# Lead-in by token halves: first stacks loaded by halves from two queues, the first pair's maxima used per query half, features from rounded halves

## The chip, the cores and the metric

One core of one Trainium2 chip runs the kernel. The metric is device time in microseconds (us) from launch to end.

## The reference

A post-norm transformer layer on 1024 tokens of width 256, in float32: an attention with 16 heads of 16 columns, then a gated feed-forward of width 1024 with 2:4 sparsity.

```python
q, k, v = heads(x @ Wq.T), heads(x @ Wk.T), heads(x @ Wv.T)
scores = q k^T / sqrt(hd)                                   # causal mask
std_out = softmax(masked scores) v, heads joined, @ Wo.T
diff = x - splat_positions                                  # per head, 8 splats
gauss = exp(-0.5 * sum(diff * diff) / scales ** 2)
dirp = tanh(diff . dirn)
splat_attn = (amp*qg) kg^T + directional_strength * (amp*qg*qd) (kg*kd)^T
gsa_out = the same with scores + position_sensitivity * splat_attn
attn = (1 - blend) * std_out + blend * gsa_out
x = layernorm(x + attn)
h = silu(x @ w_gate) * (x @ w_up)      # keep the 2 largest of each 4 by magnitude
x = layernorm(x + h @ w_down)
```

## The kernel before, in words

Each engine runs its own instructions in order; semaphores tie them together. TensorE (PE) multiplies, ScalarE (ACT) takes exponentials and copies, VectorE (DVE) reduces and subtracts, GpSimd (POOL) masks and issues some DMAs, SyncE (SP) issues the others. Where full float32 precision is wanted, a float32 matrix is cut into a rounded half and the rest (`_hi` and `_lo`, type float32r), and three products replace the one (`three`, L699 to L701).

**Lead-in.** `A_USES` is a list of uses of PSUM banks: transposes of tokens (`xt`, two tiles of 128 tokens each) and of weights (`wt`), projections of q and k (`proj, c, w, hf`: head half c, w=0 for q and 1 for k, token half hf), the transposed splat parameters (`bt`), and the features `gauss` and `dirp` (L758 to L762). `A_FIRST` is what pair 0 to 3 need (c=0), `A_LATER` the rest (c=1, and v). A feature is a Gaussian times a linear function of a tanh; the kernel folds the directional term in this way.

**Stacks.** 16 heads are 8 pairs. For a pair and head hh, the kernel gathers in `q_st` and `k_st` (three buffers, pair p uses p % 3) all rows of a long contraction: base rows (q and k, hi and lo) and feature rows. `stack` issues 12 DMAs per head for that. Rows 0 to 64 give the plain scores, rows 0 to 114 the guided ones. POOL's `constant_rows` sets each buffer first (three memsets, L418); buffers 1 and 2 lie on the memory of the lead-in's temporaries.

**Maxima.** The softmax maximum of each query is taken first: 40 ring items per pair (L828 on PE writes a ring bank, L1156 or L1163 on DVE reduces it), then a `rows` step (small DVE operations), a transpose (`turn_max`, L834), a copy to `m_t` (L1172), and POOL's DMAs (`maxima`, L498) that put the maxima as rows of `q_st`. Only then may the pair's scores start.

**Scores.** A pair has 12 steps: query half g=0 with key tiles 0 to 3, g=1 with key tiles 0 to 7. PE makes scores (L889), ACT the exponential into `pr` (L647), POOL masks diagonal tiles (L491), PE multiplies by v two steps later (L863). `turn_out` (L850) turns a finished half, DVE scales it, POOL adds the two blends (`blend_sum`, L505). Maxima items of the next pair are laid between the steps (`at_step`), ten of them (`LEAD`) ahead of the pair's first step.

**Weights.** After the last stack is loaded, SP loads the feed-forward weights into `raw`; POOL cuts them in eight `split`s (L480, L482). The list `work` hands one split to every second step from step 64 on (in pair 5, step 4 of its 12, counted from 0):

```python
if s >= SPP * (PAIRS - 3) + 4 and s % 2 == 0 and work:
    m, (n, src, hi, lo) = work.pop(0)
    split(m, n, src, hi, lo)
```

## Time and profile before

| what | value |
|---|---|
| runs of before | 441.88 and 451.04 us, median 446.46 |
| the profiled execution's own time | 442.15 us |
| its span, first to last instruction | 440.4 us |
| PE busy | 401.6 us (91%) |
| DVE busy | 321.1 us (73%) |
| ACT busy | 234.9 us (53%) |
| POOL busy | 112.4 us (26%) |
| granted TensorE clock, mean | 0.934 |

The page gives busy time per engine, a line of 40 slices (each 11 us), the chain of waits that ended last, and groups of instructions. "PEclk" is the granted clock of TensorE: 1.00 is 2.4 GHz and 0.50 is 1.2 GHz. The profiled execution is 1.75 us longer than its span.

### The profile page before, as it was taken

The page shows a single profiled execution, that of the slowest core. Times are in us where ns is not written, and L with a number is a line of the kernel's source. Part 1 is how long each engine was busy: PE and PEld are TensorE (multiplying, and loading weights), DVE is VectorE, ACT ScalarE, POOL GpSimd, SP SyncE. Part 2 cuts the span into 40 slices and gives each one's busy share as a digit, 9 for nine tenths or more (in the row PEclk, how much of TensorE's full clock was granted, in tenths as well). Part 3 has the DMA queues.
Part 4 walks back from the last instruction along what each step waited for, and adds up shares of the span by engine and source line. Part 5 has one row for each costly group of instructions (what it writes and reads, how often), then busy time and mean ns, then how long its engine had stood idle before and what let it go on. Part 6 is the DMA issues. An engine that isn't in the chain of part 4 may idle for free.

```text
span 440.4 us, 6639 instructions
## 1 busy us (share of the span) xinstructions
PE 401.6 (91%) x2218; PEld 263.5 (60%) x2218; DVE 321.1 (73%) x909; ACT 234.9 (53%) x452; POOL 112.4 (26%) x146
## 2 busy tenths in 40 slices
PE   6972799779999999999999999969998989999995
PEld 5730675356556656556556566435543558888884
DVE  1855479985888988988989979836911436999956
ACT  2653145324657766667666667535777675544200
POOL 8206701311032032032131230776432020000000
PEclk9798699855899999999999999966999999999999
DMA  6024665100006216125035045600000000000002
GB/s 192 0 38 66 104 106 92 30 4 0 1 5 98 49 25 99 26 46 98 7 64 87 5 80 94 259 5 0 2 3 1 2 0 1 0 1 1 1 1 95
DMA packets 12106, 19.69 MB, mean 45 GB/s; under 512 B 5076, under 2 KB 8148, under 8 KB 12072
## 3 DMA queue, kind: packets, MB, share of 16 engines
q1 hardware_dynamic: 10296, 18.97, 22.0%
q0 software_dynamic: 768, 0.28, 0.3%
q8 instruction: 18, 0.29, 0.3%
q10 hardware_dynamic: 1008, 0.02, 0.1%
q14 instruction: 16, 0.13, 0.1%
HBM read 5.26 MB, written 1.05 MB: 14 GB/s over the span
## 4 chain that ended last, share of the span: by engine, by line
PE 72%; DVE 7%; DMA 5%; issue 4%; ACT 4%; SPq 3%; POOL 3%; ACTq 1%; DVEq 0%
PE ps L889 17%; PE ps L828 14%; PE ps L863 14%; PE ps L799 6%; PE ps L701 4%; PE ps L699 4%; PE ps L700 4%; SPq L361 3%; DVE ps L1163 2%; PE ps L850 2%; ACT pr L647 2%; DMA sc<-L_attn_gsa_strength_dram 2%; DMA q_st<-m_t 2%; DMA raw<-in_L_ffn_w_gate_dram 1%; PE ps L758 1%
## 5 line engine op out<-in xcount | busy, mean ns | idle before, releaser
L647 ACT ACTIVATE pr<-ps 128x512 f32<-128x512 f32 (+2 forms) x320 | 158.8, 561 | 102.4 <-PE ps L889 100.0
L1163 DVE CUSTOM_DVE_ANT_0 ps<-ps,causal 128x512 f32<-128x512 f32 (+3 forms) x256 | 146.0, 613 | 40.5 <-PE ps L828 38.4
L828 PE MATMUL ps<-k_st,q_st 115*128 115x512 f32 (+5 forms) x384 | 128.3, 391 | 14.7 <-issue 11.3
L889 PE MATMUL ps<-q_st,k_st 67*128 67x512 f32 (+7 forms) x384 | 132.7, 389 | 3.9 <-DMA q_st<-m_t 3.7
L889 PEld LDWEIGHTS ps<-q_st,k_st 67*128 67x128 f32 (+1 forms) x384 | 72.3, 201 | 74.7 <-ACT pr L647 41.5
L828 PEld LDWEIGHTS ps<-k_st,q_st 65*128 65x128 f32 (+1 forms) x384 | 74.1, 208 | 31.3 <-issue 14.8
L863 PE MATMUL ps<-pr,vx 128*32 128x512 f32 (+3 forms) x768 | 85.2, 517 | 3.0 <-POOL pr L491 2.0
L491 POOL TENSOR_SCALAR_AFFINE_SELECT pr<-pr 128x512 f32<-128x512 f32 x64 | 40.5, 634 | 113.4 <-ACT pr L647 113.3
L1156 DVE TENSOR_REDUCE mpart<-ps 128x2 f32<-128x256 f32 (+2 forms) x96 | 55.0, 596 | 9.1 <-PE ps L828 8.8
L1163 DVE DVE_READ_ACCUMULATOR2_ANT mpart<- 128x1 f32 x256 | 35.8, 140 | 0.0
L863 PEld LDWEIGHTS ps<-pr,vx 128*32 128x32 f32 x768 | 15.6, 110 | 26.3 <-ACT pr L647 17.0
L505 POOL TENSOR_TENSOR attn<-otmp 128x128 f32<-128x128 f32 x16 | 7.3, 459 | 64.2 <-DVE otmp L1192 64.2
L799 PE MATMUL ps<-wd,hid 128*128 128x256 f32 x96 | 21.4, 379 | 0.0
L799 PEld LDWEIGHTS ps<-wd,hid 128*128 128x128 f32 x96 | 18.3, 190 | 2.5
L684 ACT ACTIVATE sg<-ps 128x512 f32<-128x512 f32 x16 | 9.5, 596 | 14.9 <-PE ps L701 14.9
L1188 DVE RECIPROCAL rec<-ps 128x16 f32<-128x16 f32 x16 | 4.0, 252 | 18.1 <-PE ps L850 18.1
L460 POOL TENSOR_TENSOR feat_loq<-gauss,feat_hiq 128x512 fp32r<-128x512 f32 x4 | 5.2, 1288 | 37.0 <-ACT feat_hiq L571 37.0
L534 ACT ACTIVATE rstd<-rstd 128x4 f32<-128x4 f32 (+2 forms) x6 | 1.2, 206 | 23.5 <-DVE rstd L1119 23.5
L699 PE MATMUL ps<-yt_hi,wg_hi 128*128 128x512 f32 x32 | 12.7, 398 | 0.0
L701 PE MATMUL ps<-yt_hi,wg_lo 128*128 128x512 f32 x32 | 12.6, 395 | 0.0
L701 PE MATMUL ps<-yt_hi,wu_lo 128*128 128x512 f32 x32 | 12.6, 394 | 0.0
L700 PE MATMUL ps<-yt_lo,wu_hi 128*128 128x512 f32 x32 | 12.6, 392 | 0.0
(168 smaller groups left out, 501.2 us busy)
## 6 DMA issues: line engine op xcount, KB each, us to landing
q_st<-base_hiq SPq DMA_DIRECT2D x32, 64.0 KB
q_st<-feat_hiq SPq DMA_DIRECT2D x32, 64.0 KB
k_st<-base_hik SPq DMA_DIRECT2D x32, 64.0 KB
k_st<-feat_hik SPq DMA_DIRECT2D x32, 64.0 KB
x_sb<-_attn_hidden_states_dram SPq DMA_DIRECT2D x2, 512.0 KB, 5.7
q_st<-base_loq SPq DMA_DIRECT2D x16, 64.0 KB
q_st<-feat_loq SPq DMA_DIRECT2D x16, 64.0 KB
k_st<-base_lok SPq DMA_DIRECT2D x16, 64.0 KB
```

The source lines that it names most:

```text
L361: sp.dma_start(dst[b][row:row + HD, hh, :].bitcast(F32), src[r:r + HD, c, :].bitcast(F32)).then_inc(st_loaded[b][hh], 16)
L491: pool.affine_select(out=pr[:, s % NP, :, d:d + P], in_=pr[:, s % NP, :, d:d + P], compare_op=ALU.is_ge, fill=0.0, base=0, pattern=[[0, 4] ...
L647: act.activation(pr[:, s % NP, 2 * hh + vs[0]:2 * hh + vs[-1] + 1, d:BANK], src, ACT.Exp).then_inc(exp_done, 1)
L699: pe.matmul(out, lhs[0], rhs[0], start=first, stop=False, **kw)
L700: pe.matmul(out, lhs[0], rhs[1], start=False, stop=False, **kw)
L701: return pe.matmul(out, lhs[1], rhs[0], start=False, stop=last, **kw)
L799: mm = pe.matmul(ps[:, bank, 0:D], hid[u % 4][:, c, tok], wd[:, m, :], start=(m == 0), stop=(m == HC - 1))
L828: mm = pe.matmul(ps[:, slot, at:at + n], q_st[b][0:rows, hh, i * P:(i + 1) * P], k_st[b][0:rows, hh, first:first + n], start=(v == v0), st ...
L863: mm = pe.matmul(ps[32 * t:32 * t + 32, 7, off:BANK], vx[:, kt, 2 * p + t // 2, :], pr[:, s % NP, t, off:BANK], start=(kt == 0), stop=(kt ...
L889: mm = pe.matmul(ps[:, bank, j * width:(j + 1) * width], k_st[b][0:rows, hh, kt * P:(kt + 1) * P], q_st[b][0:rows, hh, q:q + width], start ...
L1156: dve.tensor_reduce(mpart[:, c, i, hh, v:v + nv], ps[:, slot, :].rearrange("p (v n) -> p v n", v=nv)[:, :, 0:n], AX, ALU.max).then_inc(rin ...
L1163: ins = dve.tensor_tensor_reduce(out=ps[:, slot, at:at + n], in0=ps[:, slot, at:at + n], in1=causal[:, BANK - n:BANK], scale=1.0, scalar=- ...
```

## The change

The inputs are loaded in quarters of tokens. Pair 0's stacks are loaded by token halves: SP takes the base rows of half 0 and all features of head 0, POOL the base rows of half 1 and all features of head 1. POOL's cutting of features (L460) and its two masks of `xs` (L449, L452) go to DVE. Features are made by three products from `base_hi` and `base_lo`, so the copies `lin` and the scaling of q go; the factor is in the exponential (`scale=SCALE`). The linear function of the tanh (L1088) is folded into parameters. Pair 0's maxima are joined and used per query half (`TURNS`), so its first four steps run before the maxima of half 1. All 40 ring items of the next pair are then laid between steps 4 to 11 of pair 0. `constant_rows(2)` waits for the end of all features. The splits move to steps 4 to 7 of pairs 6 and 7.

```diff
+    TURNS = [(0, (g,)) for g in range(G)] + [(p, tuple(range(G))) for p in range(1, PAIRS)]
+    A_FIRST = ([("xt", 0), ("xt", 1), ("wt", 0), ("wt", 1), ("proj", 0, 0, 0), ("proj", 0, 1, 0),
+                ("xt", 2), ("xt", 3), ("proj", 0, 0, 1), ("proj", 0, 1, 1), ("bt", 0)]
+               + [(k, 0, w, hf) for hf in range(2) for w in range(2) for k in ("gauss", "dirp")])
...
+    lead = [("a", a_index[u]) for u in A_LATER if u[0] not in ("gauss", "dirp")]
+    mine, others = row_items(0, 0), row_items(0, 1)
+    before = lead[:4] + merged(mine, lead[4:]) + [("rows", 0)]
+    for f, (c, w, hf) in enumerate(features):
+        if c == 1:
+            before += [("a", a_index[(k, c, w, hf)]) for k in ("gauss", "dirp")] + [others.pop(0), ("lo", f), others.pop(0)]
+            if f == TPG:
+                before.append(("turn_max", 0))
     at_step = [[] for _ in steps]
+    for s in range(TPG):
+        at_step[s] += others[:3]
+        del others[:3]
+    nexts = stream[per_pair:per_pair + LEAD]
+    at_step[TPG - 1] += others + [("rows", 1)] + nexts[:TURN_LAG] + [("turn_max", 1)] + nexts[TURN_LAG:]
...
+        def first_base(queue, done, w, hf):
+
+            queue.wait_ge(reused[0], 3)
+            queue.wait_ge(a_act, A_ACT[a_index[("proj", 0, w, hf)] + 1])
+            queue.wait_ge(a_dve, A_DVE[a_index[("proj", 0, w, hf)] + 1])
+            for hh in range(2):
+                stack(queue, 0, hh, ("bq", "bk")[w], done[hf][hh], slice(hf * BANK, hf * BANK + BANK))
...
+            for w in range(2):
+                first_base(pool, st_pool, w, 1)
+            first_features(pool, st_pool, 1)
+
+            pool.wait_ge(a_pe, a_index[("dirp", 0, 1, 1)] + 1)
+            pool.wait_ge(feat_l, 4)
+            constant_rows(1)
+            pool.wait_ge(a_pe, len(A_USES))
+            pool.wait_ge(feat_l, 8)
+            for b in range(2, NB):
+                constant_rows(b)
...
+                    if len(gs) == G:
+                        pool.dma_start(q_st[p % NB][row:row + 2, :, :].bitcast(F32),
+                                       m_t[32 * a:32 * a + 32, k % 2, :]).then_inc(m_loaded, 16)
+                    else:
+                        for hh in range(KC):
+                            first = 16 * a + 8 * hh
+                            pool.dma_start(q_st[p % NB][row:row + 2, hh, BANK * gs[0]:BANK * (gs[0] + 1)].bitcast(F32),
+                                           m_t[first:first + 8, k % 2, :]).then_inc(m_loaded, 16)
...
-                if s >= SPP * (PAIRS - 3) + 4 and s % 2 == 0 and work:
+                if steps[s][0] >= PAIRS - 2 and TPG <= s % SPP < 2 * TPG and work:
...
                     src = ps[:, score_bank[n], 0:len(vs) * width].rearrange("p (v q) -> p v q", q=width)
                     act.activation(pr[:, s % NP, 2 * hh + vs[0]:2 * hh + vs[-1] + 1, d:BANK], src,
-                                   ACT.Exp).then_inc(exp_done, 1)
+                                   ACT.Exp, scale=SCALE).then_inc(exp_done, 1)
...
-                    pe.matmul(ps[:, bank, :], bt[:, c, 0], lin[c][w][:, cols], start=True, stop=False)
-                    mm = pe.matmul(ps[:, bank, :], bt[:, c, 2], sq[c][w][:, cols], start=False, stop=True)
+                    mm = three(ps[:, bank, :], (bt_hi[:, c, j], bt_lo[:, c, j]),
+                               (base_hi[w][:, c, cols], base_lo[w][:, c, cols]), True, kind == "dirp")
+                    if kind == "gauss":
+                        mm = pe.matmul(ps[:, bank, :], bt_sq[:, c], sq[c][:, w, cols], start=False, stop=True)
...
+            def feature_low(f):
+
+                c, w, hf = features[f]
+                cols = slice(hf * BANK, hf * BANK + BANK)
+                dve.wait_ge(feat_h, f + 1)
+                dve.tensor_tensor(feat_lo[w][:, c, cols], gauss[c][:, w, cols], feat_hi[w][:, c, cols].bitcast(F32),
+                                  ALU.subtract).then_inc(feat_l, 1)
```

Three places where instructions moved, by the order in which an engine issues them. First POOL between the features and pair 0's maxima, before (`feat_lo` rows are the cutting, `q_st0<-m_t` the maxima of pair 0):

```order
L460 TENSOR_TENSOR feat_lok<-gauss0,feat_hik 128x512 [waits feat_h] x2
L418 MEMSET q_st1 128x2048 [waits feat_l,a_pe]
L418 MEMSET k_st1 64x2048 [waits reused1] x2
L418 MEMSET q_st2 128x2048 [waits reused1]
L418 MEMSET k_st2 64x2048 [waits reused2] x2
L460 TENSOR_TENSOR feat_loq<-gauss1,feat_hiq 128x512 [waits feat_h,reused2]
L460 TENSOR_TENSOR feat_loq<-gauss1,feat_hiq 128x512 [waits feat_h]
L460 TENSOR_TENSOR feat_lok<-gauss1,feat_hik 128x512 [waits feat_h] x2
L498 DMA q_st0<-m_t 2x16x128 [waits ring_free]
L498 DMA q_st0<-m_t 2x16x128
```

And the same place in the changed kernel:

```order
L380 DMA k_st0<-feat_hik 16x512 [waits feat_l,feat_h]
L380 DMA k_st0<-feat_lok 16x512
L380 DMA k_st0<-feat_hik 16x512
L465 MEMSET q_st1 128x2048 [waits feat_l,a_pe]
L465 MEMSET k_st1 64x2048 [waits reused1] x2
L465 MEMSET q_st2 128x2048 [waits feat_l,a_pe,reused1]
L465 MEMSET k_st2 64x2048 [waits reused2] x2
L550 DMA q_st0<-m_t 2x4x128 [waits ring_free,reused2]
L550 DMA q_st0<-m_t 2x4x128 x3
```

The memsets of buffer 2 now stand behind the last feature and directly ahead of the DMAs of the first maxima.

Second PE where pair 0's scores begin (first row with `m_loaded`), before:

```order
L762 MATMUL ps<-lin1,bt 128x512 [waits a_dve,a_act]
L828 MATMUL ps<-k_st0,q_st0 128x512 [waits ring_free] x5
L828 MATMUL ps<-k_st1,q_st1 128x256 [waits reused1,st_loaded10,ring_free]
...
L834 MATMUL ps<-ident,mrow 64x128 [waits rows_ready,ring_free]
...
L889 MATMUL ps<-q_st0,k_st0 128x512 [waits a_dve,a_act,m_loaded]
L828 MATMUL ps<-k_st1,q_st1 128x512 [waits ring_free]
L889 MATMUL ps<-q_st0,k_st0 128x512 [waits a_dve,a_act]
```

And after:

```order
L750 MATMUL ps<-base_hik,bt_lo 128x512
L882 MATMUL ps<-k_st0,q_st0 128x384 [waits ring_free] x2
L946 MATMUL ps<-q_st0,k_st0 128x512 [waits a_dve,a_act,m_loaded]
L882 MATMUL ps<-k_st0,q_st0 128x512 [waits ring_free]
L946 MATMUL ps<-q_st0,k_st0 128x512 [waits a_dve,a_act]
L882 MATMUL ps<-k_st0,q_st0 128x512 [waits ring_free]
```

The scores now follow straight on the last feature, and what is laid between them are pair 0's own items (`k_st0`), not pair 1's.

Third POOL at the end of pair 5, before (`q_st0<-m_t` are here the maxima of pair 6):

```order
L505 TENSOR_TENSOR attn<-otmp 128x4x32 [waits ring_free]
L480 TENSOR_SCALAR wg_hi<-raw0 128x512 [waits raw_loaded0]
L482 TENSOR_TENSOR wg_lo<-raw0,wg_hi 128x512 [waits prep]
...
L491 AFFINE_SELECT pr<-pr 128x4x128 [waits exp_done]
L498 DMA q_st0<-m_t 2x16x128 [waits ring_free]
```

And after, from the maxima of pair 6 on:

```order
L545 DMA q_st0<-m_t 2x16x128
L536 AFFINE_SELECT pr<-pr 128x4x128 [waits exp_done] x6
L557 TENSOR_TENSOR attn<-otmp 128x4x32 [waits ring_free]
L525 TENSOR_SCALAR wg_hi<-raw0 128x512 [waits raw_loaded0]
L527 TENSOR_TENSOR wg_lo<-raw0,wg_hi 128x512 [waits prep]
...
L536 AFFINE_SELECT pr<-pr 128x4x128 [waits exp_done] x2
L545 DMA q_st1<-m_t 2x16x128 [waits ring_free]
```

Left out between are two more splits before (three stand ahead of the DMA in all) and three more after (four, with the second `blend_sum` in their middle). The first split has moved from ahead of pair 6's maxima to behind them.

## Rows read from the trace of the kernel before

**Rows 1.** The page, part 1: busy time, share of the span, instructions.

```profile
PE 401.6 (91%) x2218; PEld 263.5 (60%) x2218; DVE 321.1 (73%) x909; ACT 234.9 (53%) x452; POOL 112.4 (26%) x146
```

**Rows 2.** Busy time by stretch: length, engines, PEclk, DMA share, GB/s.

```profile
36.00:47.20 11.20, 0.00 (x0) 0.01 (x1) 2.81 (x3) 1.77 (x3) 8.40 (x6) 0.73 0.58 94
47.20:62.50 15.30, 15.26 (x89) 13.93 (x89) 9.74 (x30) 5.62 (x10) 4.93 (x3) 0.87 0.65 104
62.50:85.40 22.90, 19.99 (x62) 10.97 (x62) 22.67 (x54) 11.80 (x21) 3.88 (x3) 1.00 0.46 75
85.40:94.70 9.30, 6.83 (x16) 4.07 (x16) 9.16 (x36) 0.15 (x1) 2.63 (x3) 0.50 0.02 5
94.70:108.10 13.40, 13.37 (x46) 9.00 (x46) 8.30 (x25) 6.24 (x12) 2.54 (x4) 0.50 0.00 0
108.10:131.80 23.70, 23.70 (x140) 13.78 (x136) 19.13 (x61) 14.72 (x29) 3.77 (x7) 0.90 0.01 3
162.50:193.30 30.80, 30.80 (x205) 18.36 (x201) 27.02 (x88) 20.50 (x42) 7.19 (x13) 1.00 0.33 54
285.80:291.20 5.40, 1.52 (x14) 0.72 (x13) 0.69 (x1) 0.77 (x2) 5.31 (x7) 0.91 0.05 9
291.20:304.00 12.80, 12.77 (x49) 7.64 (x50) 6.82 (x16) 6.14 (x11) 7.24 (x8) 0.50 0.00 0
```

**Rows 3.** Timeline of POOL from 264 to 316 us: start, length.

```profile
277.79 1.24 POOL L480 TENSOR_SCALAR wg_hi<-raw 128x512 fp32r<-128x512 f32 x1 [12.57 <-DMA raw<-in_L_ffn_w_gate_dram]
279.11 1.58 POOL L482 TENSOR_TENSOR wg_lo<-raw,wg_hi 128x512 fp32r<-128x512 f32 x1
...
287.70 1.24 POOL L498 DMA_DIRECT2D q_st<-m_t  x2
...
315.53 0.46 POOL L505 TENSOR_TENSOR attn<-otmp 128x128 f32<-128x128 f32 x1 [5.45 <-DVE otmp L1192]
```

**Rows 4.** Chain of waits: the turn of half g=0 in pair 6.

```profile
313.21 0.64 PE ps L850 x4
```

**Rows 5.** Timeline of PE: the first row is that turn in pair 5, the last pair 6's start.

```profile
271.28 0.66 PE L850 MATMUL ps<-ident,o_sb 128*128 128x128 f32 x4
...
291.23 0.79 PE L889 MATMUL ps<-q_st,k_st 67*128 67x512 f32 x1 [2.49 <-DMA q_st<-m_t]
```

**Rows 6.** Timeline from 18 to 47.2 us, several engines.

```profile
18.41 0.39 PE L701 MATMUL ps<-xt_hi,w_lo 128*128 128x512 f32 x1
...
18.64 0.39 PE L699 MATMUL ps<-xt_hi,w_hi 128*128 128x512 f32 x1
...
25.35 1.10 PE L758 MATMUL ps<-lin,bt 128*128 128x512 f32 x2 [2.35 <-DVE bt L1074]
...
29.51 0.75 DVE L1091 SCALAR_TENSOR_TENSOR gauss<-gauss,spk,dirp 128x512 f32<-128x512 f32 x1
...
32.08 1.82 DVE L1091 SCALAR_TENSOR_TENSOR gauss<-gauss,spk,dirp 128x512 f32<-128x512 f32 x1
...
47.22 0.77 PE L828 MATMUL ps<-k_st,q_st 65*128 65x256 f32 x2 [11.33 <-issue]
```

**Rows 7.** Groups by form, 0 to 95 us: busy time, mean ns, idle before.

```profile
L613 ACT ACTIVATE dirp<-ps,spk 128x512 f32<-128x512 f32 x8 | 5.5, 687 | 2.6 <-PE ps L762 2.6
L571 ACT ACTIVATE feat_hik<-gauss 128x512 fp32r<-128x512 f32 x4 | 2.5, 626 | 4.3 <-DVE gauss L1094 4.3
L1011 DVE TENSOR_TENSOR xt_lo<-ps,xt_hi 128x512 fp32r<-128x512 f32 x4 | 2.6, 683 | 8.2 <-ACT xt_hi L580 8.2
```

**Rows 8.** Line L418, the memsets of the stacks: duration in ns.

```profile
L418 POOL MEMSET k_st<- x6: 1797/1798/1803, 5.1 to 50.4; 64x2048 f32 x6
```

**Rows 9.** Line L498, the DMAs of the maxima.

```profile
L498 POOL DMA_DIRECT2D q_st<-m_t x16: 594/605/750, 91.7 to 323.9; - x16
...
DMA to landing us min/median/max: 2.0/2.3/2.8
```

**Rows 10.** Line L1148, a small DVE operation of the `rows` step, in ns.

```profile
L1148 DVE CAST mrow<-mdiff x8: 181/182/1079, 88.6 to 319.9; 128x32 fp32r<-128x32 f32 x8
```

More of the change, by code:

```diff
@@ L111, in build_kernel @@
-    opening = stream[:per_pair] + [("rows", 0)]
-    later = [("a", n) for n in range(len(A_FIRST), len(A_USES))]
-    before = []
-    for n, it in enumerate(opening):
-        before.append(it)
-        while later and (n + 1) * len(A_LATER) > (len(A_LATER) - len(later)) * (len(opening) - 4):
-            before.append(later.pop(0))
-    assert not later
-    before += (stream[per_pair:per_pair + TURN_LAG] + [("turn_max", 0)]
-               + stream[per_pair + TURN_LAG:per_pair + LEAD])
-    at_step = [[] for _ in steps]
+    A_READ = {"xt": "ad", "wt": "ad", "bt": "ad", "proj": "ad", "gauss": "a", "dirp": "a", "v": "a"}
@@ new lines, in build_kernel, with merged @@
+    features = [u[1:] for u in A_USES if u[0] == "dirp"]
+    a_index = {u: n for n, u in enumerate(A_USES)}
+    def merged(items, uses):
+        out, uses = [], list(uses)
+        total = len(uses)
+        for n, it in enumerate(items):
+            out.append(it)
+            while uses and (n + 1) * total > (total - len(uses)) * len(items):
+                out.append(uses.pop(0))
+        return out + uses
+    lead = [("a", a_index[u]) for u in A_LATER if u[0] not in ("gauss", "dirp")]
@@ L126, in build_kernel @@
     turn_in = -1
-    for s in range(len(steps)):
-        run_t += cost_t[s]
+    for s in range(TPG, len(steps)):
+        run_t += cost_t[s] * (sum(cost_t[:SPP]) / sum(cost_t[TPG:SPP]) if s < SPP else 1.0)
         here = at_step[s]
@@ L154, in build_kernel @@
     vector_items = before + [it for here in at_step for it in here] + after
-    ring = [it for it in vector_items if it[0] not in ("rows", "a")]
+    ring = [it for it in vector_items if it[0] not in ("rows", "a", "lo")]
     ring_at = {it: r for r, it in enumerate(ring)}
@@ L367, in whole @@
                     for part in ("bq", "bk", "fq", "fk"):
-                        stack(p, hh, part)
+                        stack(sp, p, hh, part, st_loaded[p % NB][hh])
                     if p >= NB:
@@ L901, in _ @@
                             item(mine.pop(0))
+                if s == TPG - 1:
+                    for done in range(s - PV_LAG, TPG):
+                        values(done)
+                        for _ in range(2):
+                            item(mine.pop(0))
                 for it in mine:
                     item(it)
-                if s >= PV_LAG:
+                if s >= PV_LAG and s - PV_LAG >= TPG or s < TPG - 1 and s >= PV_LAG:
                     values(s - PV_LAG)
```

401 lines of the change are left out of this document (209 added, 192 removed).

## The prediction

> **What bounds the kernel now.** I read the busy shares first. PE is busy 91% of the span [rows 1], so a change pays only where PE stands still, where its clock is down, or where its work shrinks. The table by stretch shows where that is. A steady pair (162.5 to 193.3 us) takes 30.8 us, PE is busy for all of it at clock 1.00, DVE for 27.0 [rows 2]: PE bounds it and nothing of the change touches it. Losses stand in two places.
>
> The lead-in: PE does nothing from 36.0 to 47.2 us while SP issues pair 0's stack loads one by one; from 47.2 to 94.7 us DVE works through pair 0's maxima and ten items of pair 1 (22.67 busy of 22.9 in the middle of it) and PE falls behind; from 85.4 on the clock is 0.50, and it stays there through the first four steps of pair 0, up to 108.1 and for 4.6 us more by the 0.90 of the next stretch. Pair 1 starts at 131.8.
>
> The end of pair 5: POOL waits 12.57 us for `raw`, then makes three splits (1.24 + 1.58 us for one) ahead of the DMAs of pair 6's maxima, which go out at 287.70 [rows 3]. PE waits for them and starts pair 6 at 291.23 [rows 5]; 5.4 us with 1.5 of PE work are followed by 12.8 us at clock 0.50 [rows 2]. What this costs in all shows in the turns of g=0: 271.28 in pair 5 [rows 5] and 313.21 in pair 6 [rows 4], 41.9 us later where a steady pair needs 30.8. The loss is 41.9 - 30.8 = **11.1 us**.
>
> **The splits.** They now stand behind pair 6's maxima, at steps 4 to 7, some 25 us after the weights have landed. Nothing then keeps POOL from pair 6's maxima, so the 11.1 us go. What is late next? Two splits (5.6 us) fit between the mask of step 3 and the `blend_sum` of pair 6, for which POOL sat idle 5.45 us at 315.53 beside the one split it had there [rows 3]. The other two stand behind it; their 5.6 us end about when step 8's mask is due, and PE uses a mask only two steps later. I take nothing for it and up to 3 us as the bad end. The four of pair 7 lie where POOL and DVE have little to do: nothing. There is one contact with DVE: a small operation of the `rows` step takes 182 ns but took 1079 when it met a split [rows 10], and pair 7's `rows` step may now meet the last two splits. Three such meetings are 2.7 us, in the same bad end.
>
> The Trainium skill says the same of that contact (SBUF — State Buffer, "Who interferes with whom"): a DVE instruction with two SBUF inputs and a GpSimd instruction that reads SBUF exclude each other for the whole instruction. The product at 32.08 us, 1.82 us beside POOL's cutting against 0.75 at 29.51 [rows 6], agrees. By that rule all three meetings would happen whenever the times overlap, and the sum would be 2.7 us higher.
>
> **The lead-in, milestone by milestone.** Before: features begin on PE at 25.35, PE restarts at 47.22 [rows 6], scores at 94.7, pair 1 at 131.8 [rows 2].
>
> Start of features. The masks of `xs` on POOL go (they are a product on DVE now), but the projections of half 1 wait until DVE has gone through its chain of small operations and four cuts. ACT has 2 x 0.6 us per projection, then `bt_hi` and a table load, DVE the cuts at 0.68 [rows 7] and seven small operations. I come to 27.0 us, 1.7 later than now. The ends of this are 25.3 (nothing lost) and 29.
>
> Features of c=0. PE needs less than before: three float32r products (0.23 us from one to the next, 18.41 to 18.64) replace one float32 product (1.10 with its tail, at 25.35) [rows 6], 8.9 us for four features. But ACT now waits inside each feature: exponential and tanh (0.69 each), DVE's product (0.75), the rounding (0.63) [rows 6, 7], 2.76 us. Four are 11.0, and the first begins 1.6 us after PE's start, so the last is rounded at 39.7 and cut on DVE at 40.4, as late as now. PE has finished at 36.9, cannot go on before `wt 2` has passed ACT behind the last feature, and restarts at 41.1. That is 6.1 us earlier than 47.2. The stack loads are hidden: two queues with 24 DMAs of some 0.6 us each, half of them issued during the features, are through at 42 and 45, and the first maxima need only half 0, which is in at 39.
>
> Projections of c=1 with 12 items of half 0. On PE 12 float32r products of 256 columns for v and 6 of 512 for each projection, 11 us for all eight uses, plus 2.4 for the items, plus 2.5 if the clock has fallen in the gap before (0.73 over the 11.2 us from 36.0 means that it fell some 5 us after PE stopped) [rows 2]: 41.1 + 16.5 = 57.6.
>
> Features of c=1 with eight items. DVE: a steady pair's 27.0 us less turns and `rows` leave 24.4 for 40 items; by columns 6.8 are the twelve of half 0 and 17.6 the 28 of half 1, 0.63 for one. Eight items 5.0, four products 3.0, four cuts 2.7, and waits where ACT's rounding comes after the next exponential: 15 us, so the last cut is at 72.7.
>
> Now **the new wait**. `constant_rows(2)` needs all features done and stands ahead of the maxima's DMAs on POOL: three memsets of 1.8 us [rows 8], 5.4 (the one of `q_st` is taken as long as those of `k_st`), then four DMAs at 0.6 and 2.2 to landing [rows 9], 10.2 us in all. Scores start at 82.9, though the maxima they need were ready at about 61. PE, ACT and DVE have nothing else: PE's next instruction is the one that waits, and one item is all DVE has left. PE idles for nearly 11 us, so its clock will be at 0.50 when it resumes, as after the gap before 47.2.
>
> Steps 0 to 3 of pair 0. They carry 20 items of half 1, `rows`, and ten of pair 1: DVE 12.6 + 1 + 5.4 = 19.0. PE: before, the four steps with 12 items took 13.4 us at clock 0.50 [rows 2], 6.7 at full; with 18 items more of some 0.2 and two products by v more it is 11 at full and 22 at half. PE sets the pace in steps 0 to 2 (their nine items and twelve scores by columns, 9.6 us at half rate), DVE in step 3 (8 items 5.0, `rows` 1, four items 2.2, copy 0.3): the transposed maxima are ready at 82.9 + 18 = 101. Four DMAs and a landing, 4.6 us: step 4 starts at 105.5, against 108.1 now.
>
> Steps 4 to 11 carry all 40 items of a pair, which used to be spread over twelve steps: DVE 24.4 + 0.9 + 1 = 26.3 us. PE: pair 0 took 37.1 us before, 18 of them at half rate, so 28.1 at full; less the 5.2 that steps 0 to 3 need without their items, 22.9 remain, and about 3 more while the clock is still down. With the item pipeline starting empty I take 27.5. Pair 1 starts at 133.0, against 131.8: the whole lead-in **costs 1.2 us**. The 12 us won up to the first scores are spent on a denser pair 0, which DVE bounds, and on the gap.
>
> Everything behind is as before. 442.15 - 11.1 + 1.2 = **432.2 us**. This is against the profiled execution's own time; the median of the two runs, 446.46, is 1% above it, the lower run 441.88 is its like. I hold the two cases apart by taking the forecast as that of an execution like the lower one.
>
> **Rivals.**
> A, the lead-in pays too. It needs the clock: if it does not fall in the gap before 41 (2.5 us) and comes back after 5 us as after 47.2 rather than after 18 as after 94.7 (3 to 4 us in steps 0 to 3, 1 in 4 to 11), pair 1 starts near 126: 425 us. For it speaks that the changed steps are denser for PE; against, the same slow return after 291.2 (12.8 us).
> B, the end stall partly moves: splits meet the `rows` step and step 8's mask of pair 6 and put off pair 7's maxima by 3 to 5 us, where the raw wait had cost 11.1: 436 to 438. Rows 10 speak for a part, the two-step slack of the masks against.
> C, slower. The gap before the first scores leaves PE at 1.2 GHz, and the DVE-paced pair 0 behind it, with PE waiting in many small pieces, keeps it there. Steps 4 to 11 at half rate are 2 x 22.9 = 46 us instead of 27.5; pair 1 then starts near 151.5, and the time is 451. It is slower than before once the half rate lasts some 22 us beyond the end I assume (112), that is to 134. In the trace it lasted 27 us at most (85.4 to 112.7) [rows 2], with PE fully occupied at its end, which speaks against.
> D, the change doesn't do what it says: the half-0 maxima gain nothing because POOL holds them. That is in my sum already; it is why the lead-in gives nothing.
>
> The Trainium skill warns of moving DMAs to GpSimd (SBUF — State Buffer, the box on software descriptors: a DVE operation in a two-port mode keeps GpSimd from writing descriptors). The DMAs of the maxima took 594 to 750 ns each next to a busy DVE [rows 9], which does not show it; were each of POOL's 24 loads held for one DVE operation of 0.7, they would end 17 us later, near 61, just when half 1 is first needed, and `constant_rows(1)` and pair 1's loads behind them would still be in time, so the sum would change by 2 us at most.
>
> **How the numbers follow.** Forecast, 427 to 435.5: 0.60. A, 420 to 427: 0.15. B, 435.5 to 440: 0.17. C and other losses above 440: 0.08. The uncertain terms are the start of features (-1.7 to +2), the clock (-7.5 to +5), the splits (0 to +5). Range **424 to 440**. About 2% is what a measurement of this kernel can tell from no change; that lies at 433.3 under the profiled time and at 437.5 under the median of the two runs. Faster by over 2%: 0.62, within: 0.31, slower: 0.07.
>
> **What the profile after would show.** Right: POOL's first split behind the DMAs of pair 6's maxima, no wait for `raw`, PE at 1.00 through pairs 5 to 7; turns of g=0 of pairs 5 and 6 30.8 apart; between the last feature and the first score a gap of about 10 us on PE, filled on POOL by three memsets and four DMAs; first scores at 80 to 86; steps 4 to 11 of pair 0 with DVE over 90% busy. Wrong: a gap under 7 us, a clock that stays at 1.00 in pair 0 (A), pair 7 starting more than 35 us after pair 6 (B), pair 1 starting after 140 (C), or steady pairs of other than 30.8 us.

## The result and the profile after

| kernel | median us | range | profiled execution |
|---|---|---|---|
| before | 449.2 (10 runs) | 441.9 to 457.5 | 442.15, span 440.4 |
| after | 451.8 (11 runs) | 448.3 to 455.5 | 451.07, span 449.3 |

The changed kernel is slower: ratio 1.018, 95% interval 1.014 to 1.022, which is clear of 1 but not of a 2% change. The forecast was 432.2 us and a range of 424 to 440. The kernel before varies from one execution to the next with its clock (in later runs 436.2 us at a mean granted clock of 0.944, 451.5 at 0.913), and this ratio leaves its runs at the low end of the clock out; by the medians of all runs it would be 1.006. Of the miss of 19.6 us between 432.2 and the median of 451.8, 7.0 lie in the base: the forecast started from the execution of 442.15, the lowest of the ten, and the median of before is 449.2.

The turns of g=0 (the transposes that finish the first query half of a pair) say, in the two profiled executions, where the 8.9 us between their spans came from. In the kernel before they stand at 117.35 (pair 0), 148.16, then every 30.8 us to 271.28, at 313.2 and 338.8 (pair 5's is in [rows 5], pair 6's in [rows 4]). Three of PE's in after, of pairs 0, 6 and 7:

```profile
127.28 1.06 PE L905 MATMUL ps<-ident,o_sb 128*128 128x128 f32 x4
...
319.11 0.60 PE L905 MATMUL ps<-ident,o_sb 128*128 128x128 f32 x4
...
347.43 0.63 PE L905 MATMUL ps<-ident,o_sb 128*128 128x128 f32 x4 [1.52 <-ACT o_sb L682]
```

Pair 0's turn is 9.9 us later, pair 1's (161.94) 13.8. Pairs 1 to 5 add 2.6 (31.43 for one and not 30.8). Pair 6's comes 31.4 behind pair 5's (287.68) where it had been 41.9: 10.5 won. Pair 7's comes 28.3 behind, not 25.6: 2.7 lost. With 0.3 behind it the sum is 13.8 + 2.6 - 10.5 + 2.7 + 0.3 = 8.9. So the end stall of pair 6 went as forecast, and the lead-in, forecast at +1.2, costs 14.3 up to pair 1's start (146.06 against 131.76).

The table by stretch of after, in the columns of [rows 2]:

```profile
42.10:58.50 16.40, 16.19 (x91) 14.43 (x91) 8.10 (x31) 7.02 (x13) 6.56 (x6) 0.90 0.41 67
58.50:75.50 17.00, 11.15 (x44) 7.63 (x43) 12.97 (x34) 7.47 (x12) 0.00 (x0) 1.00 0.25 41
75.50:85.50 10.00, 0.00 (x0) 0.00 (x0) 0.45 (x1) 0.00 (x0) 7.63 (x7) 0.53 0.23 35
85.50:107.70 22.20, 21.45 (x77) 12.94 (x77) 14.68 (x42) 6.14 (x12) 2.52 (x4) 0.50 0.38 57
107.70:114.50 6.80, 3.54 (x9) 2.08 (x9) 5.45 (x25) 0.00 (x0) 2.17 (x4) 0.50 0.03 6
114.50:130.80 16.30, 16.28 (x47) 11.70 (x48) 12.22 (x32) 7.65 (x13) 0.46 (x1) 0.50 0.00 0
130.80:146.10 15.30, 14.38 (x90) 8.11 (x88) 14.13 (x52) 7.76 (x16) 3.81 (x6) 1.00 0.02 4
177.30:208.70 31.40, 31.09 (x206) 18.39 (x202) 27.42 (x90) 20.44 (x42) 7.15 (x13) 1.00 0.33 53
```

Read the clock column (ahead of the last two). It is 0.50 from 76 to 130.8 us, some 54 us; in the kernel before the same loss lasted 27 [rows 2]. Now DVE's column (the third pair of numbers): 14.68 busy of 22.2 in steps 0 to 3, where PE has 21.45. In that stretch, which ends at the transpose of the second maxima, PE at half rate sets the pace, not DVE. The timeline of PE shows the holes around it:

```profile
42.05 0.55 PE L748 MATMUL ps<-w_hi,xt_hi 128*128 128x256 f32 x1 [3.37 <-DVE w_lo L1072]
60.82 0.48 PE L748 MATMUL ps<-base_hiq,bt_hi 128*128 128x512 f32 x1 [2.31 <-DVE bt_sq L1090]
85.53 0.80 PE L946 MATMUL ps<-q_st,k_st 67*128 67x512 f32 x1 [13.57 <-DMA q_st<-m_t]
107.67 0.40 PE L888 MATMUL ps<-ident,mrow 128*32 128x128 f32 x1 [0.72 <-DVE mpart L1249]
114.52 0.80 PE L946 MATMUL ps<-q_st,k_st 67*128 67x512 f32 x1 [2.92 <-DMA q_st<-m_t]
```

The first of these answers to the start at 47.22 of [rows 6], the third to 94.7 of [rows 2]. POOL's timeline gives the 13.57 us their owner: three memsets that began when the last cut was done, then the four DMAs.

```profile
75.63 1.81 POOL L465 MEMSET q_st<- 128x2048 f32 x1 [26.85 <-DVE feat_lok L1113]
77.49 3.65 POOL L465 MEMSET k_st<- 64x2048 f32 x2
81.44 2.22 POOL L550 DMA_DIRECT2D q_st<-m_t  x4 [0.29 <-POOL k_st L465]
```

### The profile page after: what moved, and what is told of

The parts are those of the page before. It is cut to its first block, busy times and chain, and to the rows that moved or that the text cites. A ratio compares the mean times of both kernels' runs of the same rounds, so it can differ in the third digit from the quotient of the medians.

```text
span 449.3 us, 6723 instructions
## 1 busy us (share of the span) xinstructions
PE 401.9 (89%) x2235; PEld 267.7 (60%) x2235; DVE 319.3 (71%) x913; ACT 232.3 (52%) x451; POOL 115.5 (26%) x169
## 4 chain that ended last, share of the span: by engine, by line
PE 76%; DVE 10%; ACT 5%; DMA 3%; issue 2%; POOL 2%; ACTq 1%; DVEq 0%; POOLq 0%
PE ps L946 17%; PE ps L882 16%; PE ps L918 15%; PE ps L846 6%; PE ps L748 6%; PE ps L750 6%; PE ps L749 6%; DVE ps L1249 4%; ACT pr L696 2%; PE ps L905 2%; DMA sc<-L_attn_gsa_strength_dram 2%; PE ps L810 1%; DMA q_st<-m_t 1%; PE ps L830 1%; DVE mrow L1234 1%
## 5 line engine op out<-in xcount | busy, mean ns | idle before, releaser
L946 PE MATMUL ps<-q_st,k_st 67*128 67x512 f32 (+7 forms) x384 | 132.7, 389 | 16.5 <-DMA q_st<-m_t 16.5
L882 PE MATMUL ps<-k_st,q_st 65*128 65x512 f32 (+5 forms) x384 | 125.7, 387 | 2.1 <-DVE mpart L1249 2.0
L882 PEld LDWEIGHTS ps<-k_st,q_st 65*128 65x128 f32 (+1 forms) x384 | 75.1, 211 | 17.5 <-DVE mpart L1249 7.8
L749 PE MATMUL ps<-yt_lo,wg_hi 128*128 128x512 f32 x32 | 12.5, 392 | 0.0
```

What stands on the lines that cost most here:

```text
L749: pe.matmul(out, lhs[0], rhs[1], start=False, stop=False, **kw)
L882: mm = pe.matmul(ps[:, slot, at:at + n], q_st[b][0:rows, hh, i * P:(i + 1) * P], k_st[b][0:rows, hh, first:first + n], start=(v == v0), st ...
L946: mm = pe.matmul(ps[:, bank, j * width:(j + 1) * width], k_st[b][0:rows, hh, kt * P:(kt + 1) * P], q_st[b][0:rows, hh, q:q + width], start ...
```

## The experiments

Medians in us; "ratio" is to the kernel before as measured alongside, with its interval. Median over ratio gives the value of before that a ratio rests on: some 447 us for e1 to e3, 438 to 440 for e5 to e8, 445 to 446 for e9 to e11, 440 for e12. So ratios of different rows can't be set against each other; kernels are better compared by the times of their turns and by medians, of which those of the kernel before itself differ by up to 3.7 us from one set of runs to another.

| kernel | median (range) | ratio | turns g=0 of pair 0, 1 | pair 1 starts |
|---|---|---|---|---|
| after | 451.8 (448.3 to 455.5) | 1.018 (1.014 to 1.022) | 127.3, 161.9 | 146.06 |
| e1_memsets_later | 436.7 (435.0 to 439.5) | 0.977 (0.971 to 0.984) | 113.8, 148.4 | 132.55 |
| e2_splits_only | 440.3 (440.2 to 441.0) | 0.985 (0.980 to 0.991) | 122.3, 154.3 | 137.93 |
| e3_item_order | 449.1 (446.8 to 449.7) | 1.004 (1.000 to 1.007) | 125.5, 160.2 | 144.12 |
| e4_warm | 449.0 (445.6 to 452.3) | none on record | 121.0, 157.5 | 141.66 |
| e5_later_order | 434.2 (432.7 to 435.3) | 0.986 (0.976 to 0.996) | 112.9, 147.9 | 131.90 |
| e6_warm_both | 452.5 (449.4 to 456.1) | 1.028 (1.009 to 1.047) | 128.6, 163.7 | 147.77 |
| e7_best_warm | 438.0 (436.7 to 439.0) | 1.001 (0.997 to 1.004) | 115.5, 150.6 | 134.57 |
| e8_lead16 | 434.6 (433.9 to 436.3) | 0.988 (0.978 to 0.998) | 110.7, 148.0 | 131.91 |
| e9_dense | 437.7 (436.6 to 439.5) | 0.984 (0.975 to 0.993) | 114.1, 151.1 | 135.06 |
| e10_one_join | 442.2 (440.5 to 452.9) | 0.991 (0.986 to 0.997) | 124.8, 155.6 | 139.22 |
| e11_splits_apart | 435.9 (434.7 to 437.5) | 0.979 (0.968 to 0.989) | 111.7, 146.9 | 130.83 |
| e12_dense_more | 434.9 (433.4 to 436.1) | 0.989 (0.980 to 0.998) | 112.8, 148.3 | 132.28 |

The medians of before were 447.8 (19 runs) beside e1 to e4, 445.5 (13) beside e5 to e8, 447.8 (13) beside e9 to e11 and 447.2 (7) beside e12.

**e1_memsets_later.** In the changed kernel, `constant_rows(2)` goes from ahead of `maxima(0)` to one memset behind each of the first three masks.

```diff
-            pool.wait_ge(a_pe, len(A_USES))
-            pool.wait_ge(feat_l, 8)
-            for b in range(2, NB):
-                constant_rows(b)
...
                 mask(s)
+                if s == 0:
+                    pool.wait_ge(a_pe, len(A_USES))
+                    pool.wait_ge(feat_l, 8)
+                if s < 3:
+                    pool.wait_ge(masked, s + 1)
+                    constant_rows(2, (s,))
```

> The changed kernel, with the three memsets of buffer 2 taken out of the place ahead of the first maxima's DMAs and laid behind the masks of steps 0, 1 and 2 of pair 0. The memsets take 5.5 us of a 13.57 us hole on PE (trace of after: 75.63 to 81.14). Both theories expect the first scores 5.5 us earlier, near 80.0. Theory 1 (the hole makes the clock fall, and its slow return is most of the loss): a hole of 8 us still brings 0.50, but shorter, and the half rate, which lasted from 76 to 131 us, should end sooner by more than the 5.5; pair 1 starts near 137 instead of 146.1, the time is 9 us under after's, about equal to before (ratio 1.00). Theory 2 (pair 0 is paced by its density and by the second wait for maxima, whatever the clock): only the 5.5 us are won, pair 1 at 140.5, ratio to before 1.006.

Both theories were too small: 15.1 us less by the medians. PE's timeline has the first score at 75.35, 10.2 us earlier:

```profile
75.35 0.47 PE L950 MATMUL ps<-q_st,k_st 67*128 67x512 f32 x1 [0.86 <-DMA q_st<-m_t]
78.82 1.17 PE L950 MATMUL ps<-q_st,k_st 117*128 117x512 f32 x2 [1.19 <-ACT pr L700]
...
101.00 0.80 PE L950 MATMUL ps<-q_st,k_st 67*128 67x512 f32 x1 [2.33 <-DMA q_st<-m_t]
```

The memsets' 5.5 us are about half of these 10.2. The rest is the wait in front of them: in after DVE had copied the first maxima to `m_t` by 68.2 us (the copy of L1259 starts at 67.95 and takes 0.27), but POOL came to their DMAs only behind the last cut (75.49) and the memsets. Without that wait the DMAs (the first at 71.46 in e1) and their landing lie beside the features. With the hole gone, steps 0 to 3 took 25.7 us instead of 29.0. The table of e1 by stretch (last features; steps 0 to 3) shows a mean clock of 0.77 there, not 0.50, and DVE busy for 22.29 of 25.4, PE for 19.84: now DVE has the most to do.

```profile
60.80:75.40 14.60, 12.73 (x44) 8.52 (x44) 9.28 (x26) 6.84 (x11) 2.23 (x4) 0.88 0.24 40
75.40:100.80 25.40, 19.84 (x85) 11.25 (x85) 22.29 (x72) 6.46 (x13) 10.11 (x11) 0.77 0.28 46
```

**e2_splits_only.** In the kernel before:

```diff
-                if s >= SPP * (PAIRS - 3) + 4 and s % 2 == 0 and work:
+                if steps[s][0] >= PAIRS - 2 and 4 <= s % SPP < 8 and work:
```

> The kernel before, with only the condition changed that says at which steps POOL makes a split (steps 4 to 7 of pairs 6 and 7, as in the changed kernel). If the end stall was worth what the turns showed: 11.1 us less than before, less 1 to 2 us for the rows step of pair 7 that meets splits (the trace of after shows 1.6 us of idle PE near 325 us): ratio to before 0.976 to 0.98. If the stall only moves (rival B): ratio 0.985 to 0.995. Turns of g=0 of pairs 5 and 6 should be 30.8 us apart.

The stall went, as this line of PE's timeline for each of pairs 5, 6 and 7 shows: 30.8 us apart, then 27.2 (25.6 before, 28.3 in after).

```profile
277.39 0.66 PE L850 MATMUL ps<-ident,o_sb 128*128 128x128 f32 x4
...
308.16 0.65 PE L850 MATMUL ps<-ident,o_sb 128*128 128x128 f32 x4
...
335.40 0.63 PE L850 MATMUL ps<-ident,o_sb 128*128 128x128 f32 x4 [1.49 <-ACT o_sb L633]
```

That is 11.1 won and 1.6 lost. The median fell by only 7.5, and in the profiled execution pair 0's turn came 5.0 us later than in the kernel before: its first score was 1.6 us later (96.33), and the half rate lasted until 124.9 us (112.7 before), through 28.6 us in which PE had no gap. The code up to there is the kernel before's, so the edit can't be the cause; how long the clock stays down differs between two executions of the same code, and no run shows why.

**e3_item_order.** In the changed kernel, for pairs 1 to 7:

```diff
-    stream = [it for p in range(PAIRS) for g in range(G) for it in row_items(p, g)]
+    stream = [it for p in range(PAIRS)
+              for it in sorted((it for g in range(G) for it in row_items(p, g)), key=lambda it: p and it[2])]
```

> The changed kernel, with the ring items of pairs 1 to 7 in the order of the kernel before (all eight query tiles of head 0, then of head 1). Theory 3 (the new order puts the rows step where POOL masks a tile: a cast of 0.18 us takes 0.64 beside it, and PE then waits): steady pairs fall from 31.43 to 30.8 us, that is some 3.5 us in all, ratio to before 1.010. Rival (the new layout of the partial maxima or something else costs it): pairs stay at 31.4, ratio 1.018.

Theory 3 holds: the turns of pairs 1 to 6 stand at 160.2, 190.9, 221.7, 252.4, 283.2 and 314.0, 30.8 us apart, and the median falls by 2.7 (3.5 were expected). What happens is seen in after's small `cast` of the `rows` step, line L1234, answering to [rows 10]: its median is 633 ns, against 182 there.

```profile
L1234 DVE CAST mrow<-mdiff x9: 174/633/639, 61.6 to 327.8; 128x32 fp32r<-128x32 f32 x7, 128x16 fp32r<-128x16 f32 x2
```

In e3 the same line is back at 182:

```profile
L1235 DVE CAST mrow<-mdiff x9: 174/182/557, 60.0 to 322.3; 128x32 fp32r<-128x32 f32 x7, 128x16 fp32r<-128x16 f32 x2
```

In after, the cast of the pair shown begins at 200.66 and POOL's mask of step 8 at 200.63, and both end at about 201.3. The timelines of DVE and of POOL:

```profile
200.46 0.17 DVE L1231 TENSOR_TENSOR mdiff<-mpart 128x16 f32<-128x16 f32 x1
200.66 0.64 DVE L1234 CAST mrow<-mdiff 128x32 fp32r<-128x32 f32 x1
```

```profile
200.63 0.63 POOL L536 TENSOR_SCALAR_AFFINE_SELECT pr<-pr 128x512 f32<-128x512 f32 x1 [4.69 <-ACT pr L696]
```

In the old order the `rows` step has one item ahead of it in step 8 and is done before that mask starts (cast at 185.63, mask at 186.23 in the kernel before); in the new one two 512-column items stand ahead. Five of the nine casts in after meet a mask so, those between 169 and 295 us. The contact costs 0.46 us a pair; I didn't separate the other 0.2 of the 0.66. The Trainium skill (SBUF — State Buffer, "Who interferes with whom") counts the cast, and `tensor_scalar`, among the operations that can take the port pair shared with GpSimd for a whole instruction, and the trace agrees: 0.64 us, the mask's own length, where the cast alone takes 0.18. The prediction had weighed that section's rule for two inputs alone, though the operation of [rows 10] is a cast with one.

**e4_warm.** In the changed kernel, products without a use in the hole ahead of the first score:

```diff
             for it in before:
                 item(it)
+            pe.wait_ge(a_act, A_ACT[-1])
+            pe.wait_ge(a_dve, A_DVE[-1])
+            for _ in range(44):
+                pe.matmul(ps[:, score_bank[0], :], q_st[0][0:PLAIN, 0, 0:P], k_st[0][0:PLAIN, 0, 0:BANK], start=True, stop=True)
```

> The changed kernel, with 44 products of 512 columns (65 rows, float32r, output not read) on PE between its last feature product and its first score, where it stood idle for 13.57 us; at 0.24 us each at full clock they fill 10.6 us of the hole. Nothing else changes and the first scores can't come earlier. Theory 1 (clock): the half rate does not last from 76 to 131 us; steps 0 to 3 of pair 0 take 20 to 23 us instead of 29.0, pair 1 starts near 136 and the time falls by 8 to 12 us, ratio to before 0.99 to 1.00. Theory 2 (density and second wait): steps 0 to 3 stay at 27 to 29 us, ratio 1.01 to 1.018.

Neither as written. Steps 0 to 3 took 24.0 us (29.0 in after), so the clock was worth 5.0 there though it still fell in the last 2.5 us of the hole, which the products had left empty. But it fell again at the second join, and steps 4 to 11 took 33.4. The median is 2.8 under after's, where 8 to 12 were expected if the clock is the loss. The table by stretch: hole, steps 0 to 3 up to the transpose, second join, steps 4 to 11.

```profile
71.50:84.20 12.70, 10.26 (x44) 8.15 (x44) 2.90 (x7) 0.63 (x1) 7.64 (x7) 0.96 0.18 28
84.20:102.70 18.50, 16.98 (x77) 10.38 (x77) 14.34 (x42) 6.14 (x12) 2.53 (x4) 0.75 0.44 69
102.70:108.20 5.50, 3.44 (x9) 1.99 (x9) 5.47 (x25) 0.00 (x0) 2.17 (x4) 0.59 0.03 5
108.20:141.60 33.40, 31.99 (x134) 20.32 (x134) 26.77 (x84) 15.41 (x29) 4.18 (x7) 0.71 0.01 2
```

**e5_later_order** is e1 and e3 together.

> Both edits together on the changed kernel: memsets of buffer 2 behind the masks of steps 0 to 2, and the old order of ring items in pairs 1 to 7. If their gains add (one lies in the lead-in, the other is 0.66 us in each steady pair, 3.3 us in all): 433.5 us, ratio to before 0.970. If they share a cause: 436 to 437, ratio 0.977. Turns of g=0 in steady pairs 30.77 us apart.

434.2 is the lowest median of all, with e8's 434.6 and e12's 434.9 close by: 17.6 us under after and 11.3 under the median of before. Its ratio of 0.986 (0.976 to 0.996) shows it faster than the kernel before, but not by 2%. The gains add (2.5 less than e1; e3 gave 2.7). Steady turns are 30.8 us apart. Pair 1 starts at 131.90, as in the kernel before (131.76). That this is close to the 133.0 forecast for the changed kernel is luck: the first score comes at 74.48 where 82.9 was forecast, and steps 0 to 3 (25.9 us for 22.6) and 4 to 11 (31.6 for 27.5) use up the difference.

**e6_warm_both** fills the first hole with 56 products and the second with 4 ahead of the transpose and 20 ahead of step 4's first score.

```diff
+                    for _ in range(4 if it[1] == 1 else 0):
+                        pe.matmul(ps[:, slot, :], q_st[0][0:PLAIN, 0, 0:P], k_st[0][0:PLAIN, 0, 0:BANK], start=True, stop=True)
...
+                    for _ in range(20):
+                        pe.matmul(ps[:, bank, :], q_st[0][0:PLAIN, 0, 0:P], k_st[0][0:PLAIN, 0, 0:BANK], start=True, stop=True)
```

> The changed kernel with products whose output is not read in both holes of PE: 56 ahead of the first score, and in step 3 of pair 0 four ahead of the transpose of the second maxima and 20 ahead of the first score of step 4. The run with the first hole alone filled fell to 0.50 again at the second. Theory: the clock falls once in each hole, and each fall costs its own half-rate stretch. Then the clock is 1.00 through the whole of pair 0 but for the hole's rest, the turn of g=0 of pair 0 comes at 113 to 116 us (127.3 in after, 121.0 with one hole filled), and the time is 437 to 441, ratio to before 0.98. Rival: DVE paces pair 0 anyway, and the turn comes no earlier than 119: ratio 0.995 or more.

The second filling was badly sized: the 20 products ran at half rate, lasted 8.7 us and put step 4 off to 116.01. The first score came at 88.11, 2.6 us behind after's, though not because of the 56: this execution's last feature was cut 2.5 us later, and POOL issued the DMAs from 83.91 on (81.44 in after). The time of the run says nothing of the clock, but one stretch does. From the first score to the transpose this run has clock 0.99, and takes 14.7 us (first row); after took 22.1 for the same work at 0.50.

```profile
88.10:102.80 14.70, 13.21 (x78) 7.20 (x77) 13.45 (x42) 5.45 (x12) 2.53 (x4) 0.99 0.55 86
104.60:116.00 11.40, 11.40 (x30) 8.93 (x29) 3.98 (x17) 0.00 (x0) 2.17 (x4) 0.50 0.01 2
```

So the fallen clock costs after 7.4 us in steps 0 to 3, up to the transpose.

**e7_best_warm, e8_lead16, e9_dense** start from e5. e7 fills only the second join (4 and 14 products). e8 lays six more items of pair 1 into it. e9 puts one product ahead of each of step 3's first eleven items, 4 ahead of the transpose and 8 ahead of step 4.

```diff
-    nexts = stream[per_pair:per_pair + LEAD]
+    nexts = stream[per_pair:per_pair + 16]
```

> Memsets later and the old item order, and the second hole filled: four products of 512 columns ahead of the transpose of the second maxima, 14 ahead of the first score of step 4 (outputs not read). With memsets later alone the clock fell to 0.50 at 96 us and stayed there to 115.6. If that fall comes from the hole at the second join: clock 1.00 in 100 to 116 us, 5 to 8 us less than without them, 426 to 429, ratio to before 0.955 to 0.96. If PE's low clock was hidden behind DVE there: less than 2 us, ratio 0.967 to 0.97.

> Memsets later and the old item order, and pair 1's maxima items sent ahead of pair 0's step 4 raised from ten to sixteen (from pair 0's end on the order is the same). PE and DVE then have six items more for the hole before step 4, and steps 4 to 11 six less. If work laid into the hole is as good as filling it: step 4's wait for the maxima goes from 2.3 us to under 1, 1 to 4 us less than with the two edits alone, ratio 0.96 to 0.968. If the added items delay step 4's exponentials and the wait was no loss: no change, ratio 0.970, or up to 2 us more.

> Memsets later and the old item order, and in step 3 of pair 0 one product of 512 columns (output not read) ahead of each of its first eleven items, where PE was busy for 14 to 75% of the microseconds from 91 to 94.7 and the clock fell at 94.7; four more ahead of the transpose of the second maxima and eight ahead of step 4. The earlier fillings overshot: 20 and 14 products ran at half rate and put step 4 off by 3 to 7 us. If the clock holds at 1.00 through the second join, steps 4 to 6 of pair 0 run at full rate: turn of g=0 of pair 0 at 108 to 110 us instead of 112.9, time 430 to 432. If it falls all the same, or DVE paces these steps: turn at 113 to 116, time 434 to 437.

None gains. e7 and e9 are 3.9 and 3.5 us slower than e5, e8 the same. In all three the clock was down by 97 us: in e7 ahead of its 14 products, in e9 behind 15 of its 23, so the eight ahead of step 4 ran at half rate. DVE paces the last items of half 1, and PE is busy for about half of the time there (0.45 and 0.54 of the two microseconds from 93 in e9). In e8 the six items took PE's wait at the join away, step 4 began at 100.44 as in e5 (100.35), and the turn came 2.2 us earlier since steps 4 to 6 had fewer items; pair 1 started at the same time, with the same items of DVE behind it.

**e10_one_join** is e5 with pair 0's maxima joined once, as in the kernel before.

```diff
-    TURNS = [(0, (g,)) for g in range(G)] + [(p, tuple(range(G))) for p in range(1, PAIRS)]
+    TURNS = [(p, tuple(range(G))) for p in range(PAIRS)]
...
+            before += ([("a", a_index[(k, c, w, hf)]) for k in ("gauss", "dirp")] + others[:4] + [("lo", f)] + others[4:7])
...
+    before += [("rows", 0)] + nexts[:TURN_LAG] + [("turn_max", 0)] + nexts[TURN_LAG:]
```

> Memsets later and the old item order, with the maxima of pair 0 joined once, for both query halves, as in the kernel before; stacks by halves, features and splits as in the changed kernel. Half 1's 28 items then stand between the last four features, and ten items of pair 1 ahead of the first score. If the second join is what costs pair 0 (a second drained ring, a second landing and a second fall of the clock): first scores later by 10 to 13 us, near 86, but pair 0's turn of g=0 at 106 to 109 instead of 112.9, and 428 to 432 us. If joining by halves pays for itself: turn at 113 to 116, and 434 to 438 us.

Pair 1 starts 7.3 us later than in e5: this kernel with one join is the slower one. But the first score comes at 106.24, not 86, so it doesn't settle what the second join costs; steps 0 to 11, with one join, take only 33.0 us (57.4 in e5, which has 20 items of half 1 and the second maxima to do there). The loss lies in front of the first score (first row below), where half 1's items stand between the features: PE is idle for 10.7 of 45.4 us and DVE for 16.6. The two take turns in waiting for each other, and the clock falls to 0.50 four times (near 61, 75, 85 and 95 us), for a mean of 0.69. An arrangement with one join and another order of these items wasn't run.

```profile
60.80:106.20 45.40, 34.67 (x79) 19.41 (x79) 28.76 (x82) 7.57 (x12) 1.25 (x2) 0.69 0.07 11
106.20:139.20 33.00, 32.96 (x181) 20.74 (x181) 26.92 (x85) 20.64 (x41) 11.64 (x14) 0.86 0.30 50
```

**e11_splits_apart** is e5 with the splits elsewhere.

```diff
-                if steps[s][0] >= PAIRS - 2 and TPG <= s % SPP < 2 * TPG and work:
+                if divmod(s, SPP) in ((6, 4), (6, 5), (6, 10), (6, 11), (7, 4), (7, 5), (7, 6), (7, 7)) and work:
```

> Memsets later and the old item order, with POOL's splits at steps 4, 5, 10 and 11 of pair 6 and 4 to 7 of pair 7, so that none lies ahead of the rows step and the last maxima of pair 7. In the runs with splits at steps 4 to 7 pair 7's turn came 27.3 us after pair 6's, against 25.6 in the kernel before (whose splits were elsewhere). If the splits cost that: 25.6 again, 1.6 us less, 432.5. If something else does: no change, 434.

Miss: pair 7's turn came 30.5 us behind pair 6's, 3.2 more than in e5. The splits of steps 10 and 11 held up three masks, and PE waited for one (its timeline):

```profile
319.56 1.94 PE L923 MATMUL ps<-pr,vx 128*32 128x512 f32 x8 [2.12 <-POOL pr L535]
```

The place that after gives the splits is the better one. What the 1.6 to 2.7 us of pair 7 are is seen in after. The first small operation of DVE's last `rows` step took 1.24 us beside a split (0.17 otherwise), the next 0.54, and PE waited for the end of that step (last line below); in e1, e2, e3, e5, e8, e9 and e12 this wait is 1.5 to 1.6 us too, and the kernel before has none. That is 1.6 us. In after PE was then at clock 0.50 for 3.3 us, from 328.8 to 332.1, and in e8, e9 and e10 as well: pair 7's turn comes 28.3 us behind pair 6's in these four. In e1, e3, e5 and e12 the clock stayed at 1.00 there, and it is 27.3. So the other 1.1 of after is the clock again.

```profile
325.90 1.24 DVE L1222 TENSOR_TENSOR mpart<-mpart 128x16 f32<-128x16 f32 x1
327.17 0.54 DVE L1230 TENSOR_SCALAR mdiff<-mpart 128x16 f32<-128x16 f32 x1
...
328.38 0.27 PE L888 MATMUL ps<-ident,mrow 128*64 128x128 f32 x1 [1.63 <-DVE mrow L1235]
```

**e12_dense_more** is e5 with products in a bank that is free earlier, so that they fill the wait itself.

```diff
+                if it in at_step[TPG - 1][4:11] or it == ("turn_max", 1):
+                    spare = score_bank[parts_by[TPG]]
+                    pe.wait_ge(exp_done, latest(score_bank, parts_by[TPG], spare))
+                    for _ in range(6 if it == ("turn_max", 1) else 2):
+                        pe.matmul(ps[:, spare, :], q_st[0][0:PLAIN, 0, 0:P], k_st[0][0:PLAIN, 0, 0:BANK], start=True, stop=True)
```

> Memsets later and the old item order; open is why steps 4 to 11 of pair 0 take 31.5 us in every run with joining by halves (31.4 to 31.8 at a mean clock of 0.74 to 0.76), where 27.5 were predicted. PE's 30.7 busy us there are 22.7 at full rate, DVE is busy for 26.3. This kernel keeps PE occupied through step 3's end and the second join with products whose output is not read, in a bank that is free ahead of the wait for a ring bank: two ahead of each of the last seven items of half 1, six ahead of the transpose, 16 ahead of step 4. If the low clock sets the 31.5: with 1.00 through the join, steps 4 to 11 take 27 to 28 us, turn of g=0 of pair 0 is 9.5 us behind step 4's start (12.5 to 12.8 in the runs so far), and the time is 430 to 432. If DVE or the ring sets it: 31 us at any clock, 434 to 437.

This kept the clock at 1.00 through the join, and the turn of pair 0 came 9.7 us behind step 4's start (103.06), not 12.5 to 12.8. Steps 0 to 3, then 4 to 11:

```profile
74.30:103.10 28.80, 26.63 (x122) 17.42 (x123) 22.84 (x67) 6.46 (x13) 10.12 (x11) 0.88 0.31 50
103.10:132.30 29.20, 27.74 (x136) 15.00 (x134) 25.75 (x86) 14.86 (x29) 4.08 (x7) 0.94 0.05 8
```

The same eight steps in e5:

```profile
100.30:131.90 31.60, 30.41 (x135) 19.48 (x135) 26.62 (x86) 15.46 (x29) 4.06 (x7) 0.76 0.10 17
```

So the clock costs at least 2.4 us there (in e12 it fell once more, near 125 us, for 3), and the rest is mostly DVE's, busy for 25.75 of 29.2. At full clock e12's chain of waits consists of DVE's items from 103.7 to 112.7 us:

```profile
103.73 0.70 DVE ps L1265
...
104.49 0.59 DVE ps L1265
...
105.13 0.88 DVE mpart L1258 x2
...
106.67 0.59 DVE ps L1265
...
107.32 1.14 DVE mpart L1258 x2
```

The filling itself put off step 4 by 2.7 us, which is the whole gain; the time is e5's.

## Why the prediction was wrong

- **End stall: right for pair 6, wrong for pair 7.** Forecast -11.1; -10.5 in after, where the pair is 0.6 longer like every steady pair, and -11.1 in e2. The bad end for splits that meet the `rows` step came true: 1.6 us of waiting in after and in e2, and 1.1 more in after through the clock, where I had taken nothing.
- **Features and projections: roughly right.** Features started at 25.64 (27.0 forecast), PE restarted at 42.05 (41.1), the last cut ended at 75.5 (72.7). Two sums have slips: 11 + 2.4 + 2.5 for the projections is 15.9 and not 16.5, and 5.4 + 2.4 + 2.2 for the new wait is 10.0 and not 10.2. Together they moved the forecast up by 0.8 us.
- **The new wait: right in place and cause, wrong in size and in what it brings.** 13.57 us of idle PE where I said nearly 11, first score at 85.53 (82.9). Rival D, which I counted as part of the sum, named it. What I didn't price is the alternative: e1 shows that the placement costs 15 us of the final time.
- **Steps 0 to 3: the step that failed first.** Forecast 22.6 us, measured 29.0, so the term was mis-sized by 6.4. The prediction had PE's work in all four steps at half rate as 22 us; the rows give 21.45 up to the transpose of the second maxima and 25.0 with the join. It then let PE set the pace only in steps 0 to 2 and DVE in step 3, and came to 18 us until the transposed maxima are copied; that took 24.0 (DVE's copy ends at 109.55). DVE was busy for 14.68 of the 22.2 us to the transpose, PE for nearly all: at half rate PE sets the pace up to there, and e6 shows 14.7 us for the same work at full rate. So 7.4 us is what the clock costs there. The DMAs and their landing, 4.6 in the forecast, took 5.0.
- **The clock in steps 4 to 11: the second step that failed.** I assumed it back near 112 us, for which the prediction has no row; the 18 us that it took after 94.7 in the kernel before was one execution's value (28.6 in e2). It came back at 130.8. The second join had drained PE again at 107 to 114.5 us, which the prediction named as a landing of 4.6 us and not as a second hole. Steps 4 to 11: 31.5 instead of 27.5. e12 gives at least 2.4 of these 4.0 to the clock; DVE had been put at 26.3 and was busy for 26.35, but it waits in places, so that its share is 83% and not over 90.
- **Steady pairs: wrong.** I had written that nothing of the change touches them. The order of a pair's items had changed, and with it the position of `rows` against POOL's mask: 0.66 us a pair, confirmed by e3.
- **Rival C** was right in part: half rate from the gap on, into steps 4 to 11. Not right was its cause, a PE that waits in many small pieces: PE was busy for 16.28 of 16.3 us at 0.50 up to 130.8, which also refutes what I held against C, that a fully occupied PE ends the half rate. C put steps 4 to 11 at 46 us (31.5), pair 1's start at 151.5 (146.06) and the time at 451. That the profiled execution took 451.07 is luck: steady pairs and pair 7 gave the rest. It had less than 0.08.

Against the forecast: first score +2.6, steps 0 to 3 +6.4, steps 4 to 11 +4.0, that is +13.1 at pair 1's start (133.0 forecast). Behind it steady pairs +3.2 (five intervals), pair 7 +2.7, the rest -0.2. The sum is 18.8, and the profiled execution was 18.9 over the forecast.

What stays open: why the clock came back 4 us after PE resumed at 47.2 in the kernel before and some 6 after 78 in e5, but needed 18 us after 94.7 there, 28.6 after 96.33 in e2 and 15 after 100.35 in e5, though PE had hardly a wait after it resumed. And what a second join costs by itself.
